# A hand-written slot schedule on five engines: nearly every step at another slot, q and k turned apart, k's exponentials first

## The chip, the core and the metric

The kernel runs on one core of a Trainium2 chip. The metric is the device time of one execution in microseconds. The core has five engines with an instruction queue each: PE (TensorE), DVE (VectorE), ACT (ScalarE), POOL (GpSimd) and SP (SyncE, which here only issues DMAs). They meet at semaphores. Each engine takes its instructions in the order in which the program wrote them, so an instruction that waits holds up everything behind it on its engine.

## The reference, cut to what matters

Eight batches of 256 positions and 256 channels go through two layers. The first is a Mamba block, the second a linear attention over 8 heads.

```
# layer 0
xn  = layernorm(x) * (1 + scale) + shift
x_in, z = split(xn @ in_proj)                    # 512 + 512
u   = silu(causal_conv4(x_in) + conv_b)
dt_r, B, C = split(u @ x_proj)                   # 64, 16, 16
dt  = softplus(dt_r @ dt_proj + dt_b)
h_t = h_(t-1) * exp(dt_t * A) + dt_t * u_t * B_t # 512 channels x 16 states
y_t = sum_n h_t * C_t + u_t * D ;  y = y * silu(z)
x   = x + gate * (y @ out_proj)
# layer 1
xn  = layernorm(x)
q   = softmax over the 32 of a head (xn @ Wq + bq)
k   = softmax over the 256 positions (xn @ Wk + bk + mask)
v   = (xn @ Wv + bv) * mask
y   = q @ (k^T v)  per head
out = x + silu(layernorm(y) * (1 + scale) + shift) @ W_out + b_out
```

## The kernel before, in words

The recurrence is cut into units. A batch has U = 16 units: 4 chunks of 128 channels times 4 groups of 4 states, and a unit is one [128, 4 x 256] tile. There are 128 units in all, numbered g. The text calls them unit 0 to 15 of their batch.

For every unit five things happen. POOL writes dt*u*B into one of ten buffers `hs` (`inputs_of`, L445). ACT writes the four exponentials exp(dt*A) into one of two PSUM halves called `ring` (`decays`, L579). DVE scans along time (`scan_unit`, L717) and multiplies the states by C (L724). PE adds the four states of the tile up by turning them into PSUM `YT` (`sum_states`, L988). For units 5, 9 and 13 of a batch POOL does the multiplication by C instead of DVE (`states_times_c`, L454), five units later in its own queue, and PE sums such a unit one slot later. The decays of unit g may only be written once unit g-2 is through with its half of the ring: after DVE's product with C, or after the scan alone where POOL takes the product.

```
if g >= 2:
    if by_pool(g - 2):
        act.wait_ge(s_scan_done, g - 1)
    else:
        act.wait_ge(s_hc_dve, dve_units(g - 1))
```

Everything else of the two layers is hung between the units. Each engine has a loop over g from -24 to 153. In it comes the unit's own work, and then each step of a table of (slot, step) whose batch b satisfies g = 16 b + slot (`due`). A negative slot belongs to the work ahead of a batch's recurrence, slots from 16 on to the work behind it. So beside batch k's units stand the front of batch k+1 and the back of batches k-1 and k-2. The slot of a step is written by hand for each engine, and the order inside one slot is the order of the table. It is a place in a queue, not a time: what a step needs it waits for at its semaphore.

The steps and their engines, with the slots of before:

- Front. DVE `stats0` (-23); POOL `rstd0` (-17); ACT `normalize0` (-17); PE `transpose_x` (-19) ; ACT `modulated` (-16, L507); PE `in_proj_0` to `in_proj_3` (-18, -16, -14, -13; L940, L945) into PSUM `PX`; ACT `conv_last_tap_0/1` (-15, -14; L516); DVE `conv_taps_0/1` (-16, -14; L707); ACT `copy_z` (-11, L523); ACT `silus` (-9); PE `x_proj` (-9, L957); ACT `copy_xdbl` (-6, L541); PE `dt_proj_0/1` (-8, -6; L968); ACT `softplus_parts_0/1` (-5, -3; L550 to L556); POOL `softplus_0/1` (-1, 1). SP then stores B and C and loads them back, spread over all partitions (`broadcast_bc`).
- `silus(b)` is one block on ACT: load of the silu table, silu of z in two halves (L527, L529), silu of u (L535), `silu_h` of batch b-3 (L635), and the load of the exp/ln table (L660).
- Back. DVE `gate_y` after every fourth unit (L731); PE `transpose_back` (18, L1006), `out_proj` (19, L1016); ACT `copy_yg` (19, L588); DVE `gate_x` (21, L739); POOL `residual` (26); DVE `stats1` (22); POOL `rstd1` (28); ACT `normalize1` (25); PE `transpose_x1` (23); ACT `norm1` (26, L606); PE `q_and_k` (24); DVE `max_qk` (27: maximum of q, maximum of k, then q minus its maximum); ACT `exp_qk` (30); PE `v_rows` (28), `transpose_qk` (29); DVE `sum_k` (29, L760); ACT `mask_v` (31, L620), `copy_qT` (32), `copy_kT` (33); PE `k_times_v`, `q_times_att` (31); DVE `head_blocks` (32), `normalize_q` (33), `stats2` (34); POOL `rstd2` (40); ACT `normalize2` (38); PE `transpose_y` (35), `output` (37); DVE `finish` (40, L788).

PSUM banks `PX`, `PY` and `PZ` are single, so their users wait for each other. `stats`, `rstd` and `normalize` are helpers shared by three layer norms.

Of the kernel before, what the change touches and what calls it, by code (L numbers as in the profile page):

```python
# [16 lines left out]
ACT = mybir.ActivationFunctionType  # L17
# [3 lines left out]
NB, T, D, DI, N = 8, 256, 256, 512, 16  # L21
RANK, TAPS, HEADS = 64, 4, 8
# [6 lines left out]
UPC = N // NQ  # L29
U = DC * UPC  # L30
# [26 lines left out]
def due(g, slot):  # L57

    b, at = divmod(g - slot, U)
    return b if at == 0 and 0 <= b < NB else None  # L60


def by_pool(g):

    return g % U in (5, 9, 13)
# [11 lines left out]
def summed_after(g):  # L77

    return g - 1 if g >= 1 and by_pool(g - 1) else None


def sums_until(g):

    return g + 2 if by_pool(g) else g if g >= 1 and by_pool(g - 1) else g + 1


def build(nc, a, out):
    ctx = ExitStack()
    with ctx:  # L89
        def sb(name, shape):  # L90
            return ctx.enter_context(nc.sbuf_tensor(name, shape, F32))
# [4 lines left out]
        def ps(name, shape):  # L96
            return ctx.enter_context(nc.psum_tensor(name, shape, F32))

        def sem(name):
            return ctx.enter_context(nc.semaphore(name))  # L100
# [48 lines left out]
        qe = sb("qe", [P, TC, D])  # L149
# [15 lines left out]
        PY = ps("PY", [P, 2, T])  # L165
# [78 lines left out]
        s_qsub_ready = sem("qsub_ready")  # L244
        s_qe_ready = sem("qe_ready")
# [139 lines left out]
        def _(pool):  # L385
# [48 lines left out]
            def inputs_of(b, i):  # L434

                g, dc, q = U * b + i, i // UPC, i % UPC
                if g == 0:
                    pool.wait_ge(s_rows_ready, 1)
                if g == 5:
                    pool.wait_ge(s_emb_mm, 2)  # L440
                if dc == 0:
                    pool.wait_ge(b_loaded[q], 16 * (b + 1))
                if g >= DBUF:
                    pool.wait_ge(s_y_acc, sums_until(g - DBUF))
                nc.gpsimd.tensor_tensor(  # L445
                    hs[:, g % DBUF], dtu[:, b % 2, dc, :].unsqueeze(1).to_broadcast([P, NQ, T]),
                    Br[:, NQ * q:NQ * q + NQ, :], ALU.mult).then_inc(s_dbu_ready, 1)
# [23 lines left out]
            for g in range(FIRST, LAST):  # L471
                if 0 <= g < NB * U:
                    inputs_of(g // U, g % U)
                if 0 <= g - BEHIND < NB * U and by_pool(g - BEHIND):
                    states_times_c((g - BEHIND) // U, (g - BEHIND) % U)
                for slot, step in ((-17, rstd0), (-1, softplus_0), (1, softplus_1), (26, residual), (28, rstd1),
                                   (40, rstd2)):
                    b = due(g, slot)
                    if b is not None:
                        step(b)  # L480
# [3 lines left out]
        def _(act):  # L484
# [122 lines left out]
                                         scale=pcol("ln1_w", k, k + 1)).then_inc(s_xT_ready, 1)  # L607

            def exp_qk(b):
                act.wait_ge(s_qsub_ready, b + 1)  # L610
                nc.scalar.activation(qe[:, :, :], qe[:, :, :], ACT.Exp).then_inc(s_qe_ready, 1)
                act.wait_ge(s_kmax_ready, b + 1)
                for k in range(KD):
                    nc.scalar.activation(ke[:, k, :], PZ[:, k, :], ACT.Exp, bias=kmax[:, k:k + 1],
                                         accum_out=ksum[:, k:k + 1]).then_inc(s_ke_ready, 1)

            def mask_v(b):
                act.wait_ge(s_v_mm, b + 1)
# [31 lines left out]
            def silus(b):  # L650

                if b == 0:
                    silu_u(b)
                if b < NB:
                    silu_z(b)
                if 1 <= b < NB:
                    silu_u(b)
                if b >= 3:
                    silu_h(b - 3)
                nc.scalar.preload_act_table_set("natural_log_exp_and_others")  # L660

            setup()
            for g in range(FIRST, LAST):
                if 0 <= g < NB * U:
                    decays(g // U, g % U)
                for dc in range(DC):
                    b = due(g, UPC * dc - 2)
                    if b is not None:
                        skip_term(b, dc)
                for slot, step in ((-17, normalize0), (-16, modulated), (-15, conv_last_tap_0), (-14, conv_last_tap_1),  # L670
                                   (-11, copy_z), (-6, copy_xdbl), (-5, softplus_parts_0), (-3, softplus_parts_1),
                                   (19, copy_yg), (25, normalize1), (26, norm1), (30, exp_qk), (31, mask_v), (32, copy_qT),
                                   (33, copy_kT), (38, normalize2)):
                    b = due(g, slot)
                    if b is not None:
                        step(b)
                if (g + 9) % U == 0 and 0 <= (g + 9) // U < NB + 3:
                    silus((g + 9) // U)


        @block.vector
        def _(dve):
# [61 lines left out]
                stats(b, x1[:, b % 2], st1, mv1, s_st1_ready)  # L744

            def max_qk(b):
                dve.wait_ge(s_q_mm, b + 1)
                heads = PY[:, :, :].rearrange("p c (h e) -> p (c h) e", h=HEADS)
                V.tensor_reduce(qmax[:, :, :].rearrange("p c h -> p (c h)"), heads, AX.X,
                                ALU.max).then_inc(s_qmax_ready, 1)  # L750
                dve.wait_ge(s_k_mm, b + 1)
                V.tensor_reduce(kmax[:, :], PZ[:, :, :], AX.X, ALU.max, negate=True).then_inc(s_kmax_ready, 1)
                dve.wait_ge(s_qmax_ready, b + 1)
                V.tensor_tensor(qe[:, :, :].rearrange("p c (h e) -> p (c h) e", h=HEADS), heads,
                                qmax[:, :, :].rearrange("p c h -> p (c h)").unsqueeze(2).to_broadcast(
                                    [P, TC * HEADS, DH]), ALU.subtract).then_inc(s_qsub_ready, 1)
# [100 lines left out]
            for g in range(FIRST, LAST):  # L857
                if 0 <= g < NB * U:
                    scan_unit(g // U, g % U)
                for dc in range(DC):  # L860
                    b = due(g, UPC * (dc + 1))
                    if b is not None:
                        gate_y(b, dc)
                for slot, step in ((-23, stats0), (-16, conv_taps_0), (-14, conv_taps_1), (21, gate_x),
                                   (22, stats1), (27, max_qk), (29, sum_k), (32, head_blocks), (33, normalize_q),
                                   (34, stats2), (40, finish)):
                    b = due(g, slot)
                    if b is not None:
                        step(b)
                if g == -21:  # L870
                    setup()
                for at, step in ((3, setup_gate8), (8, add_emb_bias)):
                    if g == at:
                        step()
# [3 lines left out]
        def _(pe):  # L878
            M = nc.tensor.matmul

            def transposes(dst, src):

                for k in range(2):
                    for c in range(2):
                        ins = nc.tensor.transpose(dst[:, k, P * c:P * c + P], src[:, c, P * k:P * k + P], ident[:, :])
                return ins
# [164 lines left out]
                pe.wait_ge(s_qsub_ready, b + 1)  # L1051
                rows(PY, 2).then_inc(s_v_mm, 1)

            def transpose_qk(b):
                pe.wait_ge(s_qe_ready, b + 1)
                pe.wait_ge(s_ke_ready, KD * (b + 1))
                transposes(PZ, qe).then_inc(s_qT_mm, 1)
                pe.wait_ge(s_v_ready, TC * (b + 1))
                transposes(PY, ke).then_inc(s_kT_mm, 1)

# [52 lines left out]
            for g in range(FIRST, LAST):  # L1113
                if 0 <= g < NB * U and not by_pool(g):
                    sum_states(g // U, g % U)
                    if summed_after(g) is not None:
                        sum_states(summed_after(g) // U, summed_after(g) % U)
                for slot, step in ((-19, transpose_x), (-18, in_proj_0), (-16, in_proj_1), (-14, in_proj_2),
                                   (-13, in_proj_3), (-9, x_proj), (-8, dt_proj_0), (-6, dt_proj_1),
                                   (18, transpose_back), (19, out_proj), (23, transpose_x1), (24, q_and_k),  # L1120
                                   (28, v_rows), (29, transpose_qk), (31, k_times_v), (31, q_times_att),
                                   (35, transpose_y), (37, output)):
                    b = due(g, slot)
                    if b is not None:
                        step(b)
                if g == -2:
                    setup_emb()
# [39 lines left out]
```

## Time and profile before

| | us |
|---|---|
| median of 2 runs | 640.13 |
| lowest, highest | 637.67, 642.58 |
| profiled execution, its own time | 639.74 |
| its span (first to last instruction) | 637.9 |
| outside the span | 1.84 |
| busy: DVE / PE / POOL / ACT | 532.9 / 448.1 / 442.2 / 410.9 |
| mean granted clock of TensorE | 0.859 |

The rows of a timeline give start, length, engine, line, operation and operands, and in brackets how long the engine stood idle just before and who released it. Start-to-start distances are a little shorter than lengths, because the next instruction of an engine begins before the last has drained.

### The profile page before, as it was taken

To read this page: it belongs to the slowest core of one execution; us is meant where nothing else is said; L and a number is where in the kernel's file an instruction comes from. 1 tells how busy PE (TensorE), PEld (TensorE's weight loads), DVE (VectorE), ACT (ScalarE), POOL (GpSimd) and SP (SyncE) were. 2 spreads that over 40 slices of the span, in tenths; PEclk is the share of its full clock that TensorE was granted. 3 is DMA by queue.
4 is the path that set the end of the run, shared out by engine and by line. 5 is a ranking of instruction groups with operands and counts; after the bars stand their busy time and mean duration, and the time that the engine had idled before them with its cause. 6 is when DMAs were issued, how large, how long until landed. Compare 5 with 4: busy or idle time off the path is not lost. (4 is left out here: it accounts for less than half of the span.)

```text
span 637.9 us, 7133 instructions
## 1 busy us (share of the span) xinstructions
PE 448.1 (70%) x2336; PEld 362.3 (57%) x2336; DVE 532.9 (84%) x558; ACT 410.9 (64%) x890; POOL 442.2 (69%) x316
## 2 busy tenths in 40 slices
PE   2848555676776777859677768676876967766574
PEld 2536344545564656647575657465755856656462
DVE  4728999859999799989998999989998998997311
ACT  2384668367864888288846976497939873764422
POOL 3059879918994789578975899488957896761200
PEclk9978877878899997799779888989889976797985
DMA  7254031200520033002130143004400331000000
GB/s 210 85 224 162 17 133 56 78 1 27 166 100 0 25 135 134 16 25 107 65 113 1 30 163 116 1 25 135 148 1 9 119 128 37 0 18 1 16 0 16
DMA packets 21549, 45.35 MB, mean 71 GB/s; under 512 B 2997, under 2 KB 12741, under 8 KB 21510
## 3 DMA queue, kind: packets, MB, share of 16 engines
q1 hardware_dynamic: 21512, 44.90, 20.7%
q8 instruction: 18, 0.29, 0.2%
q14 instruction: 19, 0.15, 0.1%
HBM read 42.53 MB, written 2.37 MB: 70 GB/s over the span
## 5 line engine op out<-in xcount | busy, mean ns | idle before, releaser
L445 POOL TENSOR_TENSOR hs<-dtu,Br 128x1024 f32<-128x1024 f32 x128 | 298.5, 2359 | 0.0
L579 ACT ACTIVATE ring<-dt,Aneg 128x256 f32<-128x256 f32 x512 | 212.9, 465 | 77.8 <-DVE hs L724 75.5
L717 DVE TENSOR_TENSOR_SCAN ring<-ring,hs 128x1024 f32<-128x1024 f32 x104 | 237.2, 2281 | 20.9 <-ACT ring L579 20.9
L988 PE MATMUL YT<-ident,hs 128*128 128x128 f32 x1024 | 153.0, 306 | 40.2 <-DVE hs L724 38.1
L988 PEld LDWEIGHTS YT<-ident,hs 128*128 128x128 f32 x1024 | 135.6, 159 | 54.0 <-DVE hs L724 48.6
L724 DVE TENSOR_TENSOR hs<-ring,Cr 128x1024 f32<-128x1024 f32 x104 | 127.3, 1224 | 3.6
L454 POOL TENSOR_TENSOR hs<-hs,Cr 128x1024 f32<-128x1024 f32 x24 | 56.7, 2361 | 65.1 <-DVE hs L717 65.1
L403 POOL TENSOR_SCALAR ve<-mv 128x2 f32<-128x2 f32 x24 | 5.3, 220 | 99.3 <-DVE mv L690 98.1
L1033 PE MATMUL PY<-wqkvo,xT 128*128 128x256 f32 x192 | 60.4, 471 | 0.0
L717 DVE TENSOR_TENSOR_SCAN hs<-ring,hs 128x1024 f32<-128x1024 f32 x24 | 54.7, 2278 | 0.0
L1033 PEld LDWEIGHTS PY<-wqkvo,xT 128*128 128x128 f32 x192 | 47.2, 246 | 9.0
L516 ACT ACTIVATE conv<-PX,par 128x256 f32<-128x256 f32 x30 | 15.2, 555 | 56.6 <-PE PX L940 56.6
L945 PE MATMUL PX<-win,xnT 128*128 128x512 f32 x56 | 31.6, 691 | 22.3 <-ACT zs L523 13.5
L983 PE MATMUL YT<-ident,uD 128*128 128x128 f32 x64 | 15.7, 335 | 38.6 <-DVE ygT L731 38.6
L940 PE MATMUL PX<-xnT,win 128*128 128x256 f32 x120 | 37.6, 469 | 5.8 <-ACT xnT L507 4.9
L707 DVE SCALAR_TENSOR_TENSOR conv<-PX,par,conv 128x255 f32<-128x255 f32 (+2 forms) x90 | 36.3, 472 | 2.8 <-ACT conv L516 2.6
L940 PEld LDWEIGHTS PX<-xnT,win 128*128 128x128 f32 x120 | 28.2, 248 | 12.5 <-ACT xnT L507 6.9
L983 PEld LDWEIGHTS YT<-ident,uD 128*128 128x128 f32 x64 | 9.0, 171 | 42.6 <-DVE hs L724 41.7
L1016 PE MATMUL PY<-wo,yg 128*128 128x256 f32 x128 | 31.9, 406 | 0.7 <-ACT yg L588 0.7
L1016 PEld LDWEIGHTS PY<-wo,yg 128*128 128x128 f32 x128 | 26.6, 209 | 8.4 <-issue 3.7
L588 ACT ACTIVATE yg<-PZ 128x512 f32<-128x512 f32 x8 | 4.8, 597 | 38.8 <-PE PZ L1006 38.8
L945 PEld LDWEIGHTS PX<-win,xnT 128*128 128x128 f32 x56 | 10.3, 204 | 33.6 <-ACT zs L523 15.2
(124 smaller groups left out, 652.5 us busy)
## 6 DMA issues: line engine op xcount, KB each, us to landing
Br<-bc_rows SPq DMA_DIRECT2D x32, 512.0 KB, 5.0
Cr<-bc_rows SPq DMA_DIRECT2D x32, 512.0 KB, 4.4
xg<-in_x SPq DMA_DIRECT2D x8, 256.0 KB, 2.8
out<-fin SPq DMA_DIRECT2D x8, 256.0 KB, 4.7
hs<-in_ada_wT SPq DMA_DIRECT2D x3, 512.0 KB, 5.1
win<-in_in_wT SPq DMA_DIRECT2D x2, 512.0 KB, 7.2
hs<-in_W_emb SPq DMA_DIRECT2D x2, 512.0 KB
gate<-gate_rows SPq DMA_DIRECT2D x8, 128.0 KB, 3.1
```

The source lines that it names most:

```text
L445: nc.gpsimd.tensor_tensor(hs[:, g % DBUF], dtu[:, b % 2, dc, :].unsqueeze(1).to_broadcast([P, NQ, T]), Br[:, NQ * q:NQ * q + NQ, :], ALU.m ...
L454: nc.gpsimd.tensor_tensor(hs[:, g % DBUF], hs[:, g % DBUF], Cr[:, NQ * q:NQ * q + NQ, :], ALU.mult).then_inc(s_hc_pool, 1)
L579: ins = nc.scalar.activation(ring[:, g % 2, j, :], dt[:, b % 2, dc, :], ACT.Exp, scale=Aneg[:, c:c + 1])
L707: V.scalar_tensor_tensor(conv[:, dc, s:], xz_bank(b, h)[:, e, 0:T - s], w, conv[:, dc, s:], ALU.mult, ALU.add).then_inc(s_tap_done, 1)
L717: V.tensor_tensor_scan(driven if by_pool(g) else decays, decays, driven, 0.0, ALU.mult, ALU.add).then_inc(s_scan_done, 1)
L724: V.tensor_tensor(hs[:, g % DBUF], ring[:, g % 2], Cr[:, NQ * q:NQ * q + NQ, :], ALU.mult).then_inc(s_hc_dve, 1)
L940: ins = M(xz_bank(b, h)[:, e, :], win[:, k, lo:lo + P], xnT[:, k, :], start=(k == 0), stop=(k == KD - 1))
L945: ins = M(flat(xz_bank(b, h)), xnT[:, k, P * c:P * c + P], win[:, k, DI:2 * DI], start=(k == 0), stop=(k == KD - 1))
L983: ins = M(YT[:, c, :], uD[:, dc % 2, P * c:P * c + P], ident[:, :], is_transpose=True, start=(c == 0), stop=False, skip_group_check=True)
L988: ins = M(YT[:, c, :], hs[:, g % DBUF, j, P * c:P * c + P], ident[:, :], is_transpose=True, start=False, stop=(q == UPC - 1 and j == NQ - ...
L1016: ins = M(PY[:, c, :], yg[:, k, P * c:P * c + P], wo[:, k, :], start=(k == 0), stop=(k == DC - 1))
L1033: ins = M(dst[:, c, :], xT[:, k, P * c:P * c + P], wqkvo[:, w, k, :], start=False, stop=(k == KD - 1), skip_group_check=True)
```

## The change

The loops and the steps' bodies stay, except for two. `exp_qk` does k's exponentials ahead of q's. `transpose_qk` is split into `transpose_qe` and `transpose_ke`, with `v_rows` between them in PE's queue. All else is other slots and another order inside slots. A new `due_x` puts those front steps of batch 1 that have a slot between -19 and -11 (on ACT without `normalize0`) one slot later than for the other batches. The C and B transfers, the semaphores and every operation are the same.

```
+def due_x(g, slot):
+    if g == U + slot + 1:
+        return 1
+    b = due(g, slot)
+    return None if b == 1 else b
```

POOL's table:

```
-                for slot, step in ((-17, rstd0), (-1, softplus_0), (1, softplus_1), (26, residual), (28, rstd1),
-                                   (40, rstd2)):
+                for slot, step in ((-17, rstd0), (-1, softplus_0), (1, softplus_1), (25, residual), (27, rstd1),
+                                   (38, rstd2)):
```

ACT's step and tables:

```
             def exp_qk(b):
-                act.wait_ge(s_qsub_ready, b + 1)
-                nc.scalar.activation(qe[:, :, :], qe[:, :, :], ACT.Exp).then_inc(s_qe_ready, 1)
                 act.wait_ge(s_kmax_ready, b + 1)
                 for k in range(KD):
                     nc.scalar.activation(ke[:, k, :], PZ[:, k, :], ACT.Exp, bias=kmax[:, k:k + 1],
                                          accum_out=ksum[:, k:k + 1]).then_inc(s_ke_ready, 1)
+                act.wait_ge(s_qsub_ready, b + 1)
+                nc.scalar.activation(qe[:, :, :], qe[:, :, :], ACT.Exp).then_inc(s_qe_ready, 1)
...
-                    b = due(g, UPC * dc - 2)
+                    b = due(g, UPC * dc - 1)
                     if b is not None:
                         skip_term(b, dc)
-                for slot, step in ((-17, normalize0), (-16, modulated), (-15, conv_last_tap_0), (-14, conv_last_tap_1),
-                                   (-11, copy_z), (-6, copy_xdbl), (-5, softplus_parts_0), (-3, softplus_parts_1),
-                                   (19, copy_yg), (25, normalize1), (26, norm1), (30, exp_qk), (31, mask_v), (32, copy_qT),
-                                   (33, copy_kT), (38, normalize2)):
-                    b = due(g, slot)
+                for slot, step in ((-19, normalize0), (-18, modulated), (24, normalize1), (25, norm1), (18, copy_yg),
+                                   (-16, conv_last_tap_0), (-14, conv_last_tap_1), (-11, copy_z), (-8, copy_xdbl),
+                                   (-7, softplus_parts_0), (-6, softplus_parts_1), (28, exp_qk), (29, copy_qT),
+                                   (29, mask_v), (30, copy_kT), (35, normalize2)):
+                    b = (due_x if -20 < slot < -10 and step is not normalize0 else due)(g, slot)
                     if b is not None:
                         step(b)
-                if (g + 9) % U == 0 and 0 <= (g + 9) // U < NB + 3:
-                    silus((g + 9) // U)
+                if (g + 10) % U == 0 and 0 <= (g + 10) // U < NB + 3:
+                    silus((g + 10) // U)
```

DVE's table:

```
-                for slot, step in ((-23, stats0), (-16, conv_taps_0), (-14, conv_taps_1), (21, gate_x),
-                                   (22, stats1), (27, max_qk), (29, sum_k), (32, head_blocks), (33, normalize_q),
-                                   (34, stats2), (40, finish)):
-                    b = due(g, slot)
+                for slot, step in ((-23, stats0), (-17, conv_taps_0), (-14, conv_taps_1), (19, gate_x),
+                                   (21, stats1), (26, max_qk), (28, sum_k), (30, head_blocks), (31, normalize_q),
+                                   (31, stats2), (40, finish)):
+                    b = (due_x if -20 < slot < -10 else due)(g, slot)
```

PE's steps and table:

```
-            def transpose_qk(b):
+            def transpose_qe(b):
                 pe.wait_ge(s_qe_ready, b + 1)
                 pe.wait_ge(s_ke_ready, KD * (b + 1))
                 transposes(PZ, qe).then_inc(s_qT_mm, 1)
+
+            def transpose_ke(b):
                 pe.wait_ge(s_v_ready, TC * (b + 1))
                 transposes(PY, ke).then_inc(s_kT_mm, 1)
...
-                for slot, step in ((-19, transpose_x), (-18, in_proj_0), (-16, in_proj_1), (-14, in_proj_2),
-                                   (-13, in_proj_3), (-9, x_proj), (-8, dt_proj_0), (-6, dt_proj_1),
-                                   (18, transpose_back), (19, out_proj), (23, transpose_x1), (24, q_and_k),
-                                   (28, v_rows), (29, transpose_qk), (31, k_times_v), (31, q_times_att),
-                                   (35, transpose_y), (37, output)):
-                    b = due(g, slot)
+                for slot, step in ((16, transpose_back), (17, out_proj), (29, k_times_v), (-20, transpose_x),
+                                   (-19, in_proj_0), (-16, in_proj_1), (-13, in_proj_2), (-12, in_proj_3),
+                                   (-10, x_proj), (-9, dt_proj_0), (-8, dt_proj_1), (23, transpose_x1), (24, q_and_k),
+                                   (27, transpose_qe), (27, v_rows), (28, transpose_ke), (30, q_times_att),
+                                   (34, transpose_y), (38, output)):
+                    b = (due_x if -20 < slot < -10 else due)(g, slot)
```

## Rows read from the trace of the kernel before

**Rows 1.** Windows by batch: first unit's start to the next batch's; busy per engine.

```profile
45.16:108.71 63.55, 41.04 (x204) 31.83 (x204) 59.24 (x57) 42.69 (x93) 56.76 (x34) 0.80 0.30 104
108.71:181.72 73.01, 51.79 (x257) 40.46 (x258) 61.75 (x60) 47.37 (x105) 56.33 (x37) 0.85 0.21 69
320.27:388.68 68.41, 51.72 (x285) 42.95 (x284) 64.46 (x68) 49.81 (x110) 54.64 (x39) 0.88 0.22 71
524.40:587.09 62.69, 44.31 (x239) 37.96 (x239) 58.90 (x52) 37.52 (x85) 37.84 (x24) 0.81 0.08 26
587.09:637.90 50.81, 31.32 (x148) 24.16 (x148) 10.57 (x28) 16.01 (x27) 5.31 (x13) 0.78 0.03 11
```

**Rows 2.** Who waited for whom, whole span: us in total, times, longest.

```profile
DVE x L739 <- PE PY L1016: 17.4, 8, 4.6
...
DVE rk L760 <- ACT ke L614: 8.7, 8, 1.6
...
POOL ve L403 <- DVE mv L690: 98.1, 10, 25.5
```

**Rows 3.** Timeline of DVE in batch 4, from unit 4 on.

```profile
342.25 2.30 DVE L717 TENSOR_TENSOR_SCAN ring<-ring,hs 128x1024 f32<-128x1024 f32 x1 [0.80 <-ACT ring L579]
...
346.06 2.28 DVE L717 TENSOR_TENSOR_SCAN hs<-ring,hs 128x1024 f32<-128x1024 f32 x1
349.85 0.69 DVE L739 TENSOR_TENSOR x<-PY,gate 128x512 f32<-128x512 f32 x1 [1.51 <-PE PY L1016]
350.46 2.29 DVE L717 TENSOR_TENSOR_SCAN ring<-ring,hs 128x1024 f32<-128x1024 f32 x1
...
353.92 0.74 DVE L687 BATCH_NORM_STATS2 st<-x 128x6 f32<-128x256 f32 x2
...
381.67 0.17 DVE L760 RECIPROCAL rk<-ksum 128x2 f32<-128x2 f32 x1 [1.07 <-ACT ke L614]
```

**Rows 4.** Timeline of ACT in batch 4: decays, the block silus, softplus parts.

```profile
345.84 1.67 ACT L579 ACTIVATE ring<-dt,Aneg 128x256 f32<-128x256 f32 x4 [1.52 <-DVE hs L724]
...
350.51 1.28 ACT L527 ACT_TABLE_LOAD   x1
...
356.09 1.67 ACT L579 ACTIVATE ring<-dt,Aneg 128x256 f32<-128x256 f32 x4
...
366.65 0.59 ACT L550 ACTIVATE dt<-PX 128x512 f32<-128x512 f32 x1
...
369.38 1.67 ACT L579 ACTIVATE ring<-dt,Aneg 128x256 f32<-128x256 f32 x4 [0.33 <-DVE hs L724]
```

**Rows 5.** Timeline of PE after waits of 3.1 to 3.6 us; the last behind 491.48.

```profile
92.48 3.68 PE L988 MATMUL YT<-ident,hs 128*128 128x128 f32 x16 [3.46 <-DVE hs L724]
...
286.43 0.39 PE L1029 MATMUL PY<-rows,ones 97*128 97x512 bf16 x1 [3.49 <-ACT xT L635]
...
288.38 2.78 PE L988 MATMUL YT<-ident,hs 128*128 128x128 f32 x24
...
494.14 3.75 PE L988 MATMUL YT<-ident,hs 128*128 128x128 f32 x24
```

**Rows 6.** Timeline of ACT and DVE at the first units.

```profile
45.06 1.00 ACT L507 ACTIVATE xnT<-PX,m0b,m0s 128x256 f32<-128x256 f32 x2
45.96 1.67 ACT L579 ACTIVATE ring<-dt,Aneg 128x256 f32<-128x256 f32 x4
...
50.59 2.43 DVE L707 SCALAR_TENSOR_TENSOR conv<-PX,par,conv 128x255 f32<-128x255 f32 x6 [1.87 <-ACT conv L516]
```

**Rows 7.** Timeline of all engines after the last unit.

```profile
588.27 0.42 DVE L731 TENSOR_TENSOR ygT<-YT,zs 128x256 f32<-128x256 f32 x1 [1.19 <-PE YT L988]
...
592.76 0.63 PE L1006 MATMUL PZ<-ident,ygT 128*128 128x128 f32 x4 [0.88 <-DVE qe L775]
...
606.54 3.62 PE L1033 MATMUL PY<-wqkvo,xT 128*128 128x256 f32 x8
...
614.99 1.89 PE L1033 MATMUL PY<-wqkvo,xT 128*128 128x256 f32 x8
```

More of the change, by code:

```diff
@@ L746, in max_qk @@
             def max_qk(b):
+                heads = PY[:, :, :].rearrange("p c (h e) -> p (c h) e", h=HEADS)
                 dve.wait_ge(s_q_mm, b + 1)
-                heads = PY[:, :, :].rearrange("p c (h e) -> p (c h) e", h=HEADS)
                 V.tensor_reduce(qmax[:, :, :].rearrange("p c h -> p (c h)"), heads, AX.X,
```

## The prediction, made before the changed kernel was run

> **What bounds the kernel now.** I read the windows by batch first. Batch 4 takes 68.41 us and DVE is busy for 64.46 of them, while PE, ACT and POOL have 14 to 19 us to spare [rows 1]. DVE is the bound, and in the middle a change of order can only win DVE's idle time, some 3.4 to 4 us a batch. Then the waits of DVE, to see what that idle time is. `gate_x` waits for `out_proj` in all 8 batches, 17.4 us in sum, and `sum_k` for k's exponentials in all 8, 8.7 us [rows 2]. The timeline of DVE shows the three waits of a settled batch: 0.80 for the decays of unit 4, 1.51 for `out_proj` and 1.07 for `ke`, together 3.38 [rows 3]. Batches 3 to 6 repeat this. Batch 1 is worse, 73.01 us with 61.75 busy [rows 1]; the waits there sum to 10.7. Behind the last unit come 50.8 us in which DVE works 10.6: a chain through all engines [rows 1]. POOL's longest waits are for DVE [rows 2], so it is ahead and nothing of it is late.
>
> **The change part by part.** DVE's work stays. Its pieces, start to start: a unit 3.46 (350.46 to 353.92), a unit of POOL's 2.20, the statistics 0.94, `gate_y` 0.33, `gate_x` 0.61 (349.85 to 350.46) [rows 3].
>
> Three waits go. `transpose_back` stands two slots earlier and `out_proj` too, both ahead of the slot-2 steps. From unit 0's end I count 1.1 for sum, 1.1 for the turning, 2 to 2.5 for `in_proj_1`, 1 for sum 1 (24 of its kind in 2.78 [rows 5]), 3.7 for `out_proj`, 16 matmuls where eight of the same width take 1.89 [rows 7]: over at 14 us of the batch, while `gate_x` comes at 17. So 1.51 goes. ACT no longer stands at `copy_yg`, so 0.80 goes. `ke` is ready a unit ahead of `sum_k`, so 1.07 goes. That is -3.38 in a settled batch.
>
> New waits come in their place, behind ACT. (a) `silus` moves from behind decays 7 to behind decays 6. In before the block starts at 350.5 and decays 8 follow at 356.09: 5.6 us [rows 4]. Decays 6 can't start before unit 4's product is done, E; so ACT needs 1.6 + 5.6 + 1.7 (decays 7), and unit 7 can start at E+9.0. DVE has to fill that with `gate_y` 0.33, unit 5 2.20, `stats1` 0.94 and unit 6 3.46, less 0.08 of overlap: E+6.85 [rows 3, 4]. The wait is 2.15, plus 0.15 for `in_proj_3`, which now follows sum 4. Before, two whole units and the statistics lay over the same block. I take 2.3 in batches 3 to 6; in 1 and 2 `silu_h` is missing (-0.9), so 1.4; in 7 there are only two table loads and `silu_h`, 0.1.
>
> (b) The softplus parts move to slots 9 and 10, right behind it, and with `norm1` they stand ahead of decays 10. They last 2.4 each (366.65 to 369.05) [rows 4]. From unit 7's start, t: PE, idle until unit 6 is summed, works sums, `x_proj`, `output`, sum 7, `dt_proj_0` and `transpose_x1` until t+6.1; `norm1` t+7.0, softplus t+9.4, decays 10 t+11.1. DVE reaches unit 10 at t+11.0 (two units, `gate_y`, `finish` 0.6, unit 9, `stats0`). A wait of 0.2 with PE's clock high.
>
> (c) `mask_v` stands ahead of decays 14 and waits for `v_rows`. From unit 11's end, u: sum 0.9, q's turning 0.45, `v_rows` 2.1, latencies: u+3.6; `mask_v` and decays 14 to u+6.1. DVE reaches unit 14 at u+6.0. Wait 0.1 to 0.2. `head_blocks` at slot 14 then waits some 0.3 for `k_times_v`, which needs `copy_kT` behind decays 14, and `conv_taps_1` about 0.1.
>
> Now TensorE's clock. Ahead of (b) and (c) PE stands idle for 3.3 to 3.5 us. In before there are eight waits of 3.1 to 3.6, and after seven of them the next work ran at the lower of the clock's levels, 1.2 GHz, for about 3 us: 16 matmuls of sums in 3.68 us, 24 in 3.75, against 24 in 2.78 after the one where it stayed at 2.4 [rows 5]. At 1.2 the same chain is 1.2 to 1.6 us later, and both chains have no slack left. I weigh it with 0.85: (b) 1.3, (c) 1.4. Sum of the new waits in a settled batch: 2.3 + 1.3 + 1.4 + 0.4 = 5.4, bounds 3.2 (high throughout) and 6.0. Against 3.38 that is **+2.0 a batch**, for four batches **+8.0** (bounds -0.8 and +10.4).
>
> One step of (a) can be weighed against a page. In the trace each load of a table takes 1.28, and decays 8 follow 5.6 after the block's first load has begun [rows 4]. The Trainium skill, "ScalarE: Activation LUTs", section "What ACT_TABLE_LOAD costs", adds a drain of about 1.38 us to each switch. By that, two more microseconds and a half would stand in the block; by the row the block is 5.6 with whatever drain there is, and the activations fill what the loads leave. The sum goes by the row.
>
> **Batch 0.** `normalize0` and `modulated` of batch 1 stand ahead of decays 0. The first moves from before to before, the second costs its 0.9 (45.06 to 45.96) and a wait for PE's turning: +1.87 to the first unit. In exchange the wait of 1.87 for the convolution, its like of 0.70 and part of the order behind them go [rows 6], so that unit 4 starts 0.9 earlier than before. Then `due_x` bites: `in_proj_2` of batch 1 is at slot 4 behind sum 4, `copy_z` and `in_proj_3` follow it one after the other, and all stand ahead of `silus`. From E: sum to 1.7, `in_proj_2` 3.6, `copy_z` 4.2, `in_proj_3` 6.1, the rest of the block and decays 7 to E+10.7, DVE there at E+5.9: 4.8 us with the clock high, 7.0 with it low. The wait of 1.18 at unit 8 goes. Net +2.75 to +5; I take **+3.4**, near the high clock.
>
> **Batch 1.** 10.7 of waits go: 3.0 for the last sum (now without `in_proj_0` between), 3.5 for the decays of unit 4, 3.2 for `out_proj`, 1.07. New ones: 1.4 + 1.2 + 1.4 + 0.4 = 4.4. **-6.3.** Batch 2 (waits 5.1 before, 5.4 after): **+0.3**. Batch 7 has no front behind it, so (b) is gone: 0.1 + 1.6 + 0.7 for 3.27: **-0.9**. `head_blocks` of batch 6 now falls ahead of the last unit's end: **+0.7**.
>
> **The end.** Before, `transpose_back` of batch 7 starts at 592.76, held by batch 6's `normalize_q`, though `ygT` is written at 588.69 [rows 7]. After, batch 6's attention is over by then: -3.6. But `v_rows` now stands behind the turning of q, which waits for both exponentials. Before it ran beside them, 614.76 to 616.9 [rows 7]; now it starts at 616.7, and `mask_v` and k's turning hang on it: +2.0. Sum **-1.6** (bounds -3.6 and 0).
>
> POOL, SP. `rstd2` and `residual` move to places where POOL is six units ahead of DVE, `inputs_of` 7 to 9 are written in time, and it has 14 us a batch to spare [rows 1]. SP's own order stays; its stores and loads hang on `xdbl`, earlier by two slots, and on units 12 to 15, unchanged. Both at nothing. If POOL's cover were gone, each unit late costs up to its 2.3.
>
> Sum against the execution's own 639.74 (0.4 under the median of the runs): +3.4 - 6.3 + 0.3 + 8.0 - 0.9 + 0.7 - 1.6 = +3.6, so **643.3 us**. With the clock high everywhere: 2.75 - 8.5 - 1.8 - 0.8 - 2.4 + 0.7 - 1.6 = -11.7, so 628. With it low at each place: +9 to 10, so 649.
>
> **The rivals.** *The clock stays high.* Then (b) and (c) vanish, 628. For it: the one wait of 3.49 that left it high [rows 5]. Against: the seven others.
>
> *Only the block silus costs.* ACT's and PE's chains behind it are shorter than my sums, since both engines have more than 15 us to spare [rows 1], and `v_rows` in the end is covered. Then a settled batch has 2.3 to 2.5 of waits (-4), batch 1 -9, batch 2 -2.6, batch 7 -2.7, batch 0 +1.5, the end -2: -18, so 621. Against it: at units 10 and 14 DVE arrives within 0.1 us of ACT by rows, with no slack.
>
> *TensorE low through slots 0 and 1: slower.* PE now rests for some 6 us ahead of sum 0, as `conv_taps_0`, `normalize_q` and `stats2` have been drawn together there. If the clock does not rise before `in_proj_1` is over, as in the end of before where `q_and_k`'s first eight took 3.6 instead of the 1.9 of `v_rows` [rows 7], `in_proj_1` ends 1.2 later than `conv_taps_1` needs it, `out_proj` takes 6.5 and `gate_x` waits 0.7 again: +1.9 in each of six batches, 655. It decides once `in_proj_1` ends later than 10 us into the batch.
>
> **Chances.** My forecast 0.54 (own range 637 to 650), clock high 0.15, only silus 0.15, slots 0 and 1 low 0.16. A measurement of this kernel tells about 2% from no change, which is 12.8 us. Faster by that: 0.16 (621 and its like); slower by that: 0.15 (653 and more); within: 0.69. The range of 8 in 10 reaches from 624 to 655.
>
> **What would show it.** In DVE's timeline a wait for `ring` ahead of unit 7 in each of batches 1 to 6, 2.0 to 2.6 from batch 3 on and 4.5 to 7 in batch 0; waits of 0 to 2 ahead of units 10 and 14; none at `gate_x` and `sum_k`. Batches 3 to 6 at 68 to 71 us, batch 1 near 67 to 69. `transpose_back` of batch 7 within 2.3 us of the last product. `v_rows` of batch 7 starting after q's exponentials. The forecast is wrong if unit 7 does not wait, if the decays of units 10 and 14 are always there, or if `gate_x` still waits.

## The result, and the profile after

The changed kernel takes 647.78 us (median of 12 runs, 645.16 to 648.80) against 641.20 for the kernel before (11 runs). The ratio is 1.0124, with a 95% interval of 1.0091 to 1.0158: slower by about 1.2%, outside the noise and inside 2%. It is the ratio of the means of the runs in the fast state, which leaves out three runs of the kernel before (643.99, 650.78 and 657.09 us), so it is not the quotient of the two medians. The profiled execution took 649.07 us with a span of 647.3. That is 9.3 above the execution profiled before, in the upper part of the 6 to 10 us that the interval stands for.

The windows by batch, of the kernel after, from each batch's first unit to the next batch's: length, then busy time of PE, its weight loads, DVE, ACT, POOL, then the granted clock. They answer to [rows 1].

```profile
47.35:118.00 70.65, 48.79 (x226) 37.85 (x224) 61.69 (x63) 44.44 (x97) 58.32 (x36) 0.74 0.27 96
118.00:187.40 69.40, 49.41 (x271) 41.20 (x270) 64.06 (x67) 48.10 (x106) 59.95 (x37) 0.86 0.24 85
327.69:397.98 70.29, 51.20 (x283) 42.73 (x283) 64.66 (x69) 49.94 (x110) 55.81 (x39) 0.88 0.23 70
596.30:647.30 51.00, 30.66 (x131) 23.54 (x130) 9.75 (x26) 15.99 (x27) 5.32 (x13) 0.73 0.03 10
```

A settled batch (the third row, batch 4) has grown from 68.41 to 70.29 us at nearly the same busy time of DVE (64.46 and 64.66). Batch 1 has shrunk from 73.01 to 69.40, although it now holds 2.3 us more of DVE's work. Batch 0 has grown by 7.1, of which 2.34 are `conv_taps_0` of batch 2, which has moved in. The end is as long as before.

The waits of DVE over the whole span, after (us in total, times, longest), for [rows 2]:

```profile
DVE ring L725 <- ACT ring L587: 49.5, 22, 13.6
...
DVE x L747 <- PE PY L1024: 5.6, 1, 5.6
...
DVE rk L768 <- ACT ke L620: 0.5, 1, 0.5
```

`gate_x` waits for `out_proj` once, in the end, and no longer in every batch; `sum_k` as good as never. What took their place is all in one line: the scan waits for ACT's decays, 49.5 us against 20.9 on the page of before. Where, the timeline of DVE in batch 4 of the kernel after tells; these are all its waits of 0.2 us or more, for [rows 3].

```profile
357.40 2.30 DVE L725 TENSOR_TENSOR_SCAN ring<-ring,hs 128x1024 f32<-128x1024 f32 x1 [2.11 <-ACT ring L587]
369.78 2.30 DVE L725 TENSOR_TENSOR_SCAN ring<-ring,hs 128x1024 f32<-128x1024 f32 x1 [1.31 <-ACT ring L587]
...
386.26 2.30 DVE L725 TENSOR_TENSOR_SCAN ring<-ring,hs 128x1024 f32<-128x1024 f32 x1 [1.62 <-ACT ring L587]
```

They are units 7, 10 and 14, in sum 5.04 us for 3.38 before. ACT's side of the first, in the timeline of the kernel after, for [rows 4]:

```profile
348.43 1.67 ACT L587 ACTIVATE ring<-dt,Aneg 128x256 f32<-128x256 f32 x4 [0.59 <-DVE hs L732]
350.11 1.28 ACT L535 ACT_TABLE_LOAD   x1
...
355.69 1.67 ACT L587 ACTIVATE ring<-dt,Aneg 128x256 f32<-128x256 f32 x4
```

Decays 6 start when unit 4's product is done, the block of silus takes 5.6 us as before, and decays 7 end at 357.36. DVE starts unit 7 at 357.40. PE ahead of the second and third wait, same kernel, for [rows 5]:

```profile
355.34 3.27 PE L996 MATMUL YT<-ident,hs 128*128 128x128 f32 x16 [3.47 <-DVE hs L732]
358.40 2.31 PE L965 MATMUL PX<-u,wxp 128*96 128x256 f32 x8
...
380.72 3.08 PE L1041 MATMUL PY<-wqkvo,xT 128*128 128x256 f32 x8
```

The 16 matmuls of sums take 3.27 us, where some 1.9 is their length at 2.4 GHz, after 3.47 us in which PE stood idle; the granted clock in them is 0.58. `v_rows` takes 3.08 where 1.89 is its length at 2.4 GHz, with a granted clock of 0.62; PE had rested for 3.29 us shortly ahead of it.

### The profile page after: what moved, and what is told of

Same layout as the page of the kernel before. It is cut to its first block and busy times, and to the rows that moved or that the text cites. A ratio compares the mean times of both kernels' runs of the same rounds, so it can differ in the third digit from the quotient of the medians.

```text
span 647.3 us, 7133 instructions
## 1 busy us (share of the span) xinstructions
PE 445.9 (69%) x2336; PEld 367.3 (57%) x2336; DVE 533.7 (82%) x558; ACT 412.0 (64%) x890; POOL 443.1 (68%) x316
## 5 line engine op out<-in xcount | busy, mean ns | idle before, releaser
L725 DVE TENSOR_TENSOR_SCAN ring<-ring,hs 128x1024 f32<-128x1024 f32 x104 | 237.4, 2283 | 49.5 <-ACT ring L587 49.5
L996 PE MATMUL YT<-ident,hs 128*128 128x128 f32 x1024 | 157.8, 311 | 79.1 <-DVE hs L732 76.9
L996 PEld LDWEIGHTS YT<-ident,hs 128*128 128x128 f32 x1024 | 139.0, 162 | 95.9 <-DVE hs L732 90.0
L1041 PE MATMUL PY<-wqkvo,xT 128*128 128x256 f32 x192 | 54.1, 432 | 0.0
L467 POOL TENSOR_TENSOR x<-x,xg 128x512 f32<-128x512 f32 x8 | 10.1, 1268 | 57.4 <-DVE x L747 57.4
L1041 PEld LDWEIGHTS PY<-wqkvo,xT 128*128 128x128 f32 x192 | 43.5, 226 | 8.9
L948 PE MATMUL PX<-xnT,win 128*128 128x256 f32 x120 | 39.9, 492 | 3.3 <-ACT xnT L515 3.3
L1024 PE MATMUL PY<-wo,yg 128*128 128x256 f32 x128 | 29.1, 381 | 0.7 <-ACT yg L596 0.7
L953 PE MATMUL PX<-win,xnT 128*128 128x512 f32 x56 | 27.8, 620 | 0.7 <-ACT zs L531 0.7
L1024 PEld LDWEIGHTS PY<-wo,yg 128*128 128x128 f32 x128 | 23.7, 190 | 3.9 <-ACT yg L596 1.0
L428 POOL TENSOR_TENSOR dt<-dt,conv 128x512 f32<-128x512 f32 x16 | 20.4, 1273 | 4.8 <-ACT conv L564 4.8
```

Source lines behind the costliest of these rows:

```text
L725: V.tensor_tensor_scan(driven if by_pool(g) else decays, decays, driven, 0.0, ALU.mult, ALU.add).then_inc(s_scan_done, 1)
L948: ins = M(xz_bank(b, h)[:, e, :], win[:, k, lo:lo + P], xnT[:, k, :], start=(k == 0), stop=(k == KD - 1))
L953: ins = M(flat(xz_bank(b, h)), xnT[:, k, P * c:P * c + P], win[:, k, DI:2 * DI], start=(k == 0), stop=(k == KD - 1))
L996: ins = M(YT[:, c, :], hs[:, g % DBUF, j, P * c:P * c + P], ident[:, :], is_transpose=True, start=False, stop=(q == UPC - 1 and j == NQ - ...
L1024: ins = M(PY[:, c, :], yg[:, k, P * c:P * c + P], wo[:, k, :], start=(k == 0), stop=(k == DC - 1))
L1041: ins = M(dst[:, c, :], xT[:, k, P * c:P * c + P], wqkvo[:, w, k, :], start=False, stop=(k == KD - 1), skip_group_check=True)
```

## The experiments

All are timed against runs of the kernel before that were taken beside them; the changed kernel stands at 1.0124 (1.0091 to 1.0158). Waits are those of DVE in each one's profile.

**1. silus back behind decays 7.** The changed kernel with

```
-                if (g + 10) % U == 0 and 0 <= (g + 10) // U < NB + 3:
-                    silus((g + 10) // U)
+                if (g + 9) % U == 0 and 0 <= (g + 9) // U < NB + 3:
+                    silus((g + 9) // U)
```

> The changed kernel with only the block silus put back one slot, behind decays 7 of a batch. Theory A, the waits at units 7 and 10 are two separate costs: the wait at unit 7 (2.11 us in batches 2 to 6) goes, one of about 1.0 comes at unit 8, unit 10 keeps its 1.3; 1.1 us a batch less, ratio to the kernel before 1.002 to 1.005. Theory B, one path runs through both: from the last product before the block over x_proj, output, dt_proj_0 and transpose_x1 on PE to the softplus parts and decays 10 there is no gap on PE, so what DVE gains at unit 7 it gives back at unit 10: 0 at unit 7, about 1.0 at unit 8, 2.3 at unit 10, ratio 1.010 to 1.014. I hold B the likelier.

Measured: 1.0098 (1.0065 to 1.0131). DVE in batch 4 of this kernel, units 8, 10 and 14:

```profile
355.72 2.30 DVE L725 TENSOR_TENSOR_SCAN ring<-ring,hs 128x1024 f32<-128x1024 f32 x1 [1.60 <-ACT ring L587]
365.06 2.30 DVE L725 TENSOR_TENSOR_SCAN ring<-ring,hs 128x1024 f32<-128x1024 f32 x1 [1.72 <-ACT ring L587]
381.54 2.30 DVE L725 TENSOR_TENSOR_SCAN ring<-ring,hs 128x1024 f32<-128x1024 f32 x1 [1.61 <-ACT ring L587]
```

The wait at unit 7 is gone, 1.60 has come at unit 8 and unit 10 has grown from 1.31 to 1.72: 3.32 for 3.42. What one slot gives, the chain over PE takes back. That is theory B, though its split (1.0 and 2.3) was off and the ratio came out just below its range. In batch 0 the wait of 7.11 became 2.50 and 3.23, 1.4 less. The timing alone doesn't tell this kernel from the changed one, as the intervals overlap.

**2. in_proj_2, in_proj_3 and copy_z of batch 1 one slot earlier.** On ACT and on PE (this is PE's line; ACT's has `and step is not normalize0` in it too):

```
-                    b = (due_x if -20 < slot < -10 else due)(g, slot)
+                    b = (due_x if -20 < slot < -13 else due)(g, slot)
```

> The changed kernel, but in_proj_2, in_proj_3 and copy_z of batch 1 at the slots of all other batches, one earlier. My theory: in_proj_2 of batch 1 no longer stands behind sum 4 and the gate of the first chunk, so the wait of 7.11 us at unit 7 of batch 0 falls to 2 to 3, and nothing else changes: 4 to 5 us less, ratio 1.004 to 1.006. Rival: PE is late in batch 0 in any case, since the small matmuls of the set-up stand ahead of it, and the wait stays above 5: ratio 1.010 or more.

Measured: 1.0060 (1.0020 to 1.0099). Unit 7 of batch 0, first in the kernel after, then here:

```profile
83.76 2.30 DVE L725 TENSOR_TENSOR_SCAN ring<-ring,hs 128x1024 f32<-128x1024 f32 x1 [7.11 <-ACT ring L587]
```

```profile
75.95 2.30 DVE L725 TENSOR_TENSOR_SCAN ring<-ring,hs 128x1024 f32<-128x1024 f32 x1 [2.12 <-ACT ring L587]
```

Five microseconds of wait are gone, the waits at units 7, 10 and 14 of all other batches are those of the changed kernel, and the ratios differ by 0.6%, some 4 us. So about half of the loss against before hangs on one slot of three steps of one batch; the two intervals still overlap a little.

**3. v_rows ahead of the turning of q.**

```
-                                   (27, transpose_qe), (27, v_rows), (28, transpose_ke), (30, q_times_att),
+                                   (27, v_rows), (27, transpose_qe), (28, transpose_ke), (30, q_times_att),
...
-                                   (-7, softplus_parts_0), (-6, softplus_parts_1), (28, exp_qk), (29, copy_qT),
-                                   (29, mask_v), (30, copy_kT), (35, normalize2)):
+                                   (-7, softplus_parts_0), (-6, softplus_parts_1), (28, exp_qk), (29, mask_v),
+                                   (30, copy_qT), (30, copy_kT), (35, normalize2)):
```

> The changed kernel with v_rows ahead of the turning of q on PE, and copy_qT one slot later on ACT, behind decays 14. My theory: v_rows ends 0.7 to 0.9 earlier, so the wait at unit 14 falls from 1.62 to 0.7 to 0.9 in batches 2 to 7, the wait ahead of head_blocks grows by up to 0.5, and in the end v_rows runs beside the exponentials as before (1.5 to 2 us less): together 3 to 7 us, ratio 1.002 to 1.008. Rival: k_times_v now waits for two copies and head_blocks takes all of it back; the end alone gives 2 us, ratio 1.009 to 1.010.

Measured: 1.0102 (1.0062 to 1.0141). The wait at unit 14 fell from 1.62 to between 1.0 and 1.2 in batches 1, 2 and 6 and is gone in batch 4, but one of 1.05 and 1.19 has come in batches 3 and 5, where there was none, and in batch 7 it grew from 1.56 to 2.28. `head_blocks` waits 0.5 to 1.3 in batches 1 to 5. In batch 4 that wait is all that is left of the two:

```profile
387.76 0.61 DVE L775 SCALAR_TENSOR_TENSOR att<-PZ,rk,blockmask 128x128 f32<-128x128 f32 x2 [1.08 <-PE PZ L1082]
```

The sum of the waits in batches 2 to 5 is 5.2 to 5.4, against 4.7 to 5.0 in the changed kernel; in batch 6 it is 5.6 against 6.4. The rival describes this better than my theory: in the batches `head_blocks`, which waits for `k_times_v`, takes it back. In the end `head_blocks` of batch 7 waits 5.88 instead of 7.87, the 2 us that `v_rows` beside the exponentials was forecast to be worth.

**4. TensorE kept busy.** On PE, from batch 1 on, matmuls whose results nobody reads:

```
+            def keep_busy(n):
+                for _ in range(n):
+                    M(YT[:, TC:2 * TC, :], ones3[:, 0:P], rows3[:, 0:TC * P], start=True, stop=True,
+                      skip_group_check=True)
...
+                if U <= g < NB * U and g % U == 4:
+                    keep_busy(18)
+                if U <= g < NB * U and g % U == 10:
+                    keep_busy(16)
```

They go to a second half of the bank in which the states are summed (`YT` is made twice as wide for it, not shown), and change the sums there, so only the time of this kernel is of use.

> The changed kernel with extra bfloat16 matmuls that nobody reads on PE, from batch 1 on, in its two idle stretches: 18 at the end of slot 4 and 16 at the end of slot 10, each lot about 1.8 us at the high clock inside an idle stretch of 3.3 to 3.5. My theory: TensorE stays at 2.4 GHz through the chains behind, the wait at unit 10 falls from 1.3 to 0.2 to 0.5 and that at unit 14 from 1.62 to 0 to 0.3, 2 to 2.5 us a batch, 12 to 16 us in all: ratio 0.987 to 0.994. Rival: the chains are as long whatever the clock, or the extra matmuls delay the sums behind them: waits unchanged or longer, ratio 1.012 or more.

Measured: 0.9859 (0.9803 to 0.9916), 2.6% below the changed kernel with 34 more matmuls a batch. Units 10 and 14 don't wait at all in batches 2 to 5.

**5. The same, written to free banks.**

```
+                if U <= g < NB * U and g % U == 4:
+                    pe.wait_ge(s_gated, g // U)
+                    keep_busy(PY, 18)
+                if U <= g < NB * U and g % U == 10:
+                    pe.wait_ge(s_vabs_ready, 2 * min(g // U + 2, NB))
+                    keep_busy(PX, 16)
```

> The run before this one with the extra matmuls, but written to banks that stand free at the time (PY at slot 4, PX at slot 10), so that the whole computation stands. My theory, the clock: the same as there, waits at unit 10 of 0 to 0.5 and at unit 14 of 0 to 0.2, ratio 0.983 to 0.991. Rival: what sped up the other one was that its sums were disturbed, not the clock: ratio 1.010 to 1.014.

Measured: 0.9872 (0.9794 to 0.9950). PE in batch 4 of this kernel:

```profile
345.34 2.13 PE L1124 MATMUL PY<-rows,ones 97*128 97x256 bf16 x18
348.98 1.97 PE L996 MATMUL YT<-ident,hs 128*128 128x128 f32 x16 [1.50 <-DVE hs L732]
350.78 1.89 PE L965 MATMUL PX<-u,wxp 128*96 128x256 f32 x8
...
370.86 1.90 PE L996 MATMUL YT<-ident,hs 128*128 128x128 f32 x8 [1.54 <-DVE hs L732]
```

Behind the first lot the sums take 1.97 us instead of 3.27, at a granted clock of 1.00 instead of 0.58, and `x_proj` 1.89 instead of 2.31. So the rival, that disturbed sums had sped up the kernel of experiment 4, is out. Units 10 and 14 don't wait in batches 2, 3 and 5. The last line is the exception that shows the same thing: in batch 4 the 8 matmuls that sum unit 11 took 1.90 at a granted clock of 0.55 (1.09 is their length at 2.4 GHz) in spite of 16 matmuls ahead of them. They stand ahead of `v_rows`, and in batch 4 alone unit 14 waited 1.61 again. The wait at unit 7, which has no PE in it, is 2.11 in every batch from 2 to 6, as without the edit. `conv_taps_1` still waits, 0.3 to 1.0 in batches 2, 3, 4 and 6.

**6 and 7. Both together, and with silus behind decays 7.** The edits are those of 5 and 2, then those of 5, 2 and 1.

> PE kept busy as in the run beside it, and in_proj_2, in_proj_3 and copy_z of batch 1 at the slots of the other batches. If the two costs are separate, they add: another 4 to 6 us less, ratio 0.975 to 0.985. If they share a path in batch 0, there is no more than 2 us: ratio 0.983 to 0.990.

> The run beside it (PE kept busy, batch 1 at its own slots) with silus behind decays 7. Theory B said that the path over PE takes back what unit 7 gains. With the clock high that path has about 1 us of room, so now part of the gain should stay: no wait at unit 7, 1.6 at unit 8, 0.3 to 1 at unit 10, in sum 0 to 0.5 us less a batch: ratio 0.001 to 0.006 below its neighbour. Rival: ACT's own block decides and the move is worth nothing or costs: ratio equal to the neighbour or above.

Measured: 0.9810 (0.9739 to 0.9882) and 0.9816 (0.9748 to 0.9884). From 5 to 6 the wait at unit 7 of batch 0 goes from 6.27 to 2.12, and the ratio falls by 0.6% again, though the intervals overlap. In 7 the waits of most settled batches at units 8 and 10 are 1.61 and 0.22, against 2.11 at unit 7 in 6: 0.3 us a batch less in the profile, as forecast, and nothing that the timing can tell. That agrees with a chain over PE that has, with the clock high, the room that it lacked in experiment 1; where unit 10 waited 1.80 and 1.15 (batches 2 and 6) nothing was won.

**8. k's exponentials first, in the old slots alone.** `exp_qk` as in the change, nothing else.

> The kernel before with only exp_qk's order changed, k's exponentials ahead of q's. My theory: the two exponentials of k end 0.5 earlier, so the wait of sum_k falls from 1.07 to 0.5 to 0.6 in all batches: 3 to 4 us in all, ratio 0.993 to 0.996. Rival: the kernel holds k's exponentials for the maximum only and DVE's subtraction decides, or another wait takes it up: ratio 0.998 to 1.002.

Measured: 1.0036 (0.9996 to 1.0076). `sum_k` in batch 5 of this kernel:

```profile
454.69 0.17 DVE L760 RECIPROCAL rk<-ksum 128x2 f32<-128x2 f32 x1 [0.55 <-ACT ke L612]
```

The wait fell from 1.07 to 0.55 in the batches, as forecast, but the time did not follow: the whole interval lies above the forecast of 0.993 to 0.996. The profiled execution of this kernel took 649.59 us where its median is 642.22, so it can't say which wait took the gain; that stays open.

**9. The old slots, kept busy.** The kernel before, with 18 such matmuls at the end of slot 4 and 16 at the end of slot 11, both to PY.

> The kernel before (old slots) with the same kind of extra matmuls in its own two idle stretches: 18 at the end of slot 4, 16 at the end of slot 11, both to PY once it is free. This asks whether a high clock alone is worth the 2.5 per cent that it gave the new slots. My theory: in the old slots the steps behind these stretches (q_and_k with x_proj, v_rows) have a unit or more of room, and the three waits of a settled batch (0.80, 1.51, 1.07) hang on other chains: ratio 0.994 to 1.002. Rival: the clock is worth the same in either order, ratio 0.975 to 0.985; then the new slots are worth nothing at any clock.

Measured: one run at 636.36 us, the other five from 650 to 656, so no ratio can be given; the kernel before had a median of 641.93 beside it. The profiled execution took 655.05 us. PE, and then DVE, in batch 5:

```profile
415.50 3.68 PE L945 MATMUL PX<-win,xnT 128*128 128x512 f32 x4 [1.24 <-DVE conv L707]
...
426.74 4.83 PE L1016 MATMUL PY<-wo,yg 128*128 128x256 f32 x16
```

```profile
422.32 2.30 DVE L717 TENSOR_TENSOR_SCAN ring<-ring,hs 128x1024 f32<-128x1024 f32 x1 [2.49 <-ACT ring L579]
431.61 0.69 DVE L739 TENSOR_TENSOR x<-PY,gate 128x512 f32<-128x512 f32 x1 [3.20 <-PE PY L1016]
```

`in_proj_2` and `out_proj`, on which DVE's waits hang in the old slots, run low in part: 3.68 for 1.98 us and 4.83 for 3.62, and the waits are 2.49 and 3.20 for 0.80 and 1.51. It is tempting to say that the matmuls have moved the low stretches there, but that is not shown. The profiled execution of experiment 8 (649.59 us) has the old slots and none of these matmuls, and in its batch 4 PE and DVE show the first of the two all the same:

```profile
340.93 3.65 PE L945 MATMUL PX<-win,xnT 128*128 128x512 f32 x4 [1.24 <-DVE conv L707]
...
347.76 2.30 DVE L717 TENSOR_TENSOR_SCAN ring<-ring,hs 128x1024 f32<-128x1024 f32 x1 [2.50 <-ACT ring L579]
```

The second is in its batch 3, where `out_proj` took 4.48 and `gate_x` waited 4.13. What the runs do show is how often: 5 of these 6 took 650 us or more, against 7 of 60 of the kernel before in all its runs. Why the matmuls should bring that about is open. The rival, that the clock is worth the same in either order, gets no support: the single short run is 0.9% under 641.93 and not 1.5 to 2.5%. My "nothing" (0.994 to 1.002) comes near that one run and fits none of the other five.

**10. More of it.** Experiment 7 with

```
+                if U <= g < NB * U and g % U == 15:
+                    pe.wait_ge(s_qrec_ready, g // U)
+                    keep_busy(PZ, 30)
+                if g in (134, 138, 145):
+                    keep_busy(PX, 36 if g == 145 else 16)
```

> New slots, batch 1 at its own slots, silus behind decays 7, PE kept busy as before, and in two more places: 30 matmuls to PZ at the end of slot 15 (PE stands idle for over 6 us ahead of sum 0 there), and 16, 16 and 36 to PX in the idle stretches of the end (ahead of transpose_x1, transpose_qe and transpose_y of batch 7). My theory: sum 0, the turning back and in_proj_1 run at the high clock, the waits of 0.3 to 1.0 ahead of conv_taps_1 go, and of the end's chain q_and_k, v_rows and output lose up to 1.7 us each: 4 to 7 us less than the run without, ratio 0.970 to 0.977. Rival: both places had their slack elsewhere, ratio 0.980 to 0.984.

Measured: 624.39 us, 0.9728 (0.9690 to 0.9766). This is the fastest kernel of the study, 2.7% below the one before; against experiment 7 it is 0.9% less, and the intervals overlap a little. The first eight matmuls of `q_and_k` of batch 7, and its last `output`:

```profile
590.85 3.24 PE L1041 MATMUL PY<-wqkvo,xT 128*128 128x256 f32 x8
...
616.77 1.89 PE L1041 MATMUL PY<-wqkvo,xT 128*128 128x256 f32 x8
```

`output` now runs at the high clock (eight such matmuls took 3.62 us at the low one [rows 7]), `q_and_k` hardly (3.24 for 3.62). The wait ahead of `conv_taps_1` is gone in all batches but batch 3, and units 14 of batches 3 and 5 wait 1.61 again.

## Why the prediction was right

The forecast was 643.3 against 639.74, +3.6 us; timed it is +1.24%, some +8, and between the two profiles +9.3. The mechanism held, and the time came out inside the range of 637 to 650, near its upper end. Two terms, batch 0 and the end, were too small and their bounds too narrow. The rows below go by the waits of DVE in the two profiles, except where they say otherwise:

| term | forecast | measured |
|---|---|---|
| the three waits of a settled batch go | -3.38 | -3.38 |
| new ones in a settled batch | 5.4 | 4.7, 5.0, 4.7, 6.4 in batches 3 to 6 |
| batches 3 to 6 together | +8.0 | +7.4 |
| batch 0 with the wait ahead of the first unit | +3.4 (2.75 to 5) | +6.0 |
| batch 1 | -6.3 | -6.0 |
| batch 2 | +0.3 | 0.0 |
| batch 7 to the last unit | -0.9 | -0.9 |
| `head_blocks` of batch 6 ahead of the last unit's end | +0.7 | +0.8 (DVE's busy time behind it went from 10.57 to 9.75) |
| the end, by its length | -1.6 (-3.6 to 0) | +0.2 |
| the set-up, by its length | none | +0.8 |

The measured column adds up to +8.3 of the 9.4 between the two spans; most of the rest is 0.9 us more of busy time of DVE (532.88 and 533.75). The set-up is no cost of the change: PE's first matmul waits for a DMA, and that landed at 12.79 us in the profiled execution of the changed kernel, at 11.98 in that of the kernel before, and anywhere from 10.89 to 12.42 in those of the experiments. So a comparison of two single profiles is uncertain by up to 2 us from this alone.

**Step (a)** is the clearest. Forecast 2.3 at unit 7, measured 2.11 in batches 2 to 6 and 1.20 in batch 1; experiment 1 shows that it is the block's place and experiment 5 that the clock has no part in it. One detail was wrong: the block without `silu_h` stands in batches 0 and 1, not in 1 and 2 (and the sum for batch 2 took the full 5.4 after all). The row on table loads was the right choice: the block is 5.6 us here too, each load takes 1.28 and the next activation starts 0.02 behind it. So the further drain of 1.38 us a switch, for which the prediction names the Trainium skill, "ScalarE: Activation LUTs", section "What ACT_TABLE_LOAD costs", has no room in the block, and the measurement decides.

**Steps (b) and (c)** were given 1.3 and 1.4 with the clock weighed at 0.85. Unit 10 waits 1.31 in batches 2 to 5 (2.24 in 6). Unit 14 waits 1.62 in batches 2, 4 and 6 and not at all in 3 and 5, where `head_blocks` and `conv_taps_1` wait 1.3 together. The clock sorts them: PE rests for 3.29 us ahead of this chain in all five, and `v_rows` then took 3.25, 3.08 and 2.91 us in batches 2, 4 and 6, but 1.89 in 3 and 5. That the clock is the cause had only been argued from seven old waits. Experiments 4 and 5 show it: with 34 unread matmuls a batch the wait at unit 10 is gone in batches 2 to 5 and that at unit 14 in all but one batch (in experiment 4 in all), and with them 2.5% of the time. What I had not seen is that (a) and (b) are not separate costs. Experiment 1 showed one chain under both, and experiment 7 agrees.

**Batch 0** failed as a size. The step "4.8 us with the clock high, 7.0 with it low" was right at its low end, 7.11, and I had set the term "near the high clock" without a row for it. PE had stood idle for 6.04 us ahead of sum 4:

```profile
71.15 0.66 PE L991 MATMUL YT<-ident,uD 128*128 128x128 f32 x2 [6.04 <-DVE ygT L739]
...
73.31 3.18 PE L953 MATMUL PX<-win,xnT 128*128 128x512 f32 x4
```

Behind it the granted clock was 0.50 to 0.59 until `in_proj_2` was over, which took 3.18 us for 1.98. By my own rule the low clock should have been taken. Experiment 2 isolates the term: 5 us of wait, 0.6% of time. Two more waits in batch 0 were in no sum: 0.83 at `conv_taps_1` of batch 1, and 0.46 at units 11 and 15. The first unit starts 2.19 later: 0.81 is the set-up, and 1.38 the wait behind ACT's `modulated`, for which 1.87 was forecast.

**The end** failed at the step "batch 6's attention is over by then". The last lines of the kernel after, PE and DVE:

```profile
592.32 3.67 PE L996 MATMUL YT<-ident,hs 128*128 128x128 f32 x16 [1.03 <-DVE hs L732]
595.79 1.91 PE L1090 MATMUL PY<-att,qT 128*128 128x128 f32 x8
597.74 0.69 DVE L783 TENSOR_TENSOR qe<-PY,rq 128x512 f32<-128x512 f32 x1 [1.38 <-PE PY L1090]
599.42 0.39 DVE L739 TENSOR_TENSOR ygT<-YT,zs 128x256 f32<-128x256 f32 x1
599.87 0.66 PE L1014 MATMUL PZ<-ident,ygT 128*128 128x128 f32 x4 [1.00 <-DVE ygT L739]
```

`q_times_att` stands behind two sums at the low clock, `normalize_q` waits for it, and `gate_y` stands behind that and `stats2` on DVE. So `transpose_back` starts 3.6 us behind the last product, where it was 5.7 before and the forecast meant 2.1: -2.1 for -3.6. The +2.0 for `v_rows` was right, as experiment 3 shows from the other side (7.87 to 5.88). What is left, +0.3, I haven't traced.

Of the rivals, the high clock did not come by itself; made by hand, it gave a gain of some 8 us against before (experiment 5), where its sum had 11.7. "Only silus costs" is refuted by units 10 and 14. "Low through slots 0 and 1" did not happen: `gate_x` waits in no batch ahead of the end, and `in_proj_1` ran at the high clock in batch 4 (1.89 us), though the sums of unit 0 ahead of it did not. `conv_taps_1` waits 0.8 at most; in experiment 10 that wait is gone in all batches but one.

## What to carry to other kernels

A slot table moves waits about; what it is worth is read from the chain that then ends last, with one engine's whole block measured against the work that the bound engine has ahead of it. When steps are drawn together on the bound engine, look at what that does to TensorE's idle stretches: here work behind two idle stretches of over 3 us a batch ran at the low clock and DVE waited for it, and unread matmuls in these and other places, together with two changes of slots, turned a loss of 1.2% into a gain of 2.7%. Where the matmul engine has rested ahead of a chain without slack, price the chain at the low clock too. The remedy is no rule: in the old slots it made most runs longer.

## What the runs showed of the hardware that I had not expected

Extra matmuls in idle stretches can make a kernel longer. In the old slots 34 more a batch gave five runs of 650 to 656 us and one of 636, where 7 of 60 runs of the same kernel without them took 650 or more. Why is open. And the same stretch can go either way: in experiment 5 the 8 matmuls that sum unit 11 ran at the low clock in batch 4 (1.90 us, granted clock 0.55) and at the high one in batches 2, 3 and 5 (1.09 us), each time after a rest of 1.54 us with the same matmuls ahead of it. In the changed kernel `v_rows` took 1.89 us in batches 3 and 5 and about 3 in 2, 4 and 6, after the same rest of 3.29 us. So a price worked out for one batch at one clock need not hold for the next.
